# Block transposes on VectorE in place of TensorE turns, and diagonal score blocks masked apart, in a one-core transformer layer

## The chip, the cores and the metric

The kernel runs on one core of one Trainium2 chip. A time is device microseconds (us) of one execution; less is better. The core has five engines with a queue each, run in order and joined by semaphores: TensorE (PE; PEld are its weight loads), VectorE (DVE), ScalarE (ACT), GpSimd (POOL) and SyncE (SP, which here only issues DMAs). SBUF is the memory of 128 partitions beside the engines; PSUM has 8 banks of 128 partitions by 512 float32 and takes what TensorE computes.

## The reference

Two sequences of 1024 tokens. Each token's row of 256 numbers is taken from a table; attention and a feed-forward part follow, each added to its input:

```
h = W[x]
qkv = layernorm(h) @ Wqkv.T + b            # 16 heads of 16 numbers
c = q
for _ in range(3):                         # k and v stay, the context is the next query
    c = softmax(c @ (k/4).T + mask) @ v    # mask: -10000 above the diagonal
h = h + c @ out_w.T + out_b
h = h + sum_e (layernorm(h) @ w1[e]) @ w2[e]    # 8 experts
```

## The kernel before

Ahead of attention the kernel gathers the rows, normalises, projects q, k and v, and multiplies each expert's two matrices into one sum `w12` (the expert stage, in the order of `EXPERT_PLAN`). q and k are kept in DRAM as three bf16 parts each (high, middle, low) that together hold a float32.

Attention runs in 24 steps: 3 rounds of 8 (2 sequences by 4 groups of 4 heads). A step computes the scores twice.

- Row scores (`row_scores`, L989 to L1000), "natural": 128 queries on the partitions, keys along the row. They only serve the maximum of each row, and are computed one step ahead. They come in 38 units (`NAT`), word `A` of the order; a unit fills one of three PSUM banks, and TensorE may fill a bank again when the unit three before is used (`nat_used`). VectorE reduces each unit (`row_max`, L820), and at the end of either half of the units it takes the final negated maximum (`finish_max`, L827). On the diagonal block TensorE adds a second matmul (L999) of two constant matrices, which puts -10000 above the diagonal.
- The negated maximum is split in three bf16 parts on GpSimd (`split_max`), turned by TensorE (L1033, words `max0` and `max1`), copied by ScalarE and put by DMA as three more rows under the queries.
- Key scores (`key_scores`, L1012), word `B`: keys on the partitions, queries along the row, the maximum already subtracted. ScalarE takes the exponential (L676), GpSimd zeroes what lies above the diagonal (L570), and TensorE multiplies with the values (`values`, L1027, word `V`), the four heads beside each other on 32 partitions each, into one bank for half the queries (T=0, then T=1). Column 16 of the values is one, so that the sum of the exponentials comes with them.
- The context. Words `copy0` and `copy1` copy the value bank to `cT` on ScalarE (L657). Words `ctx0` and `ctx1` turn it on TensorE by four 128x128 transposes (L1044) into the bank `misc`, and VectorE divides (L834, L839) into `cn`. `copy0` is of the step itself; `copy1`, `ctx0` and `ctx1` are of the step before.
- In the first two rounds (16 steps have such a split) the context becomes three bf16 parts: `hi` and `mid` on ScalarE, `rest` and `low` on GpSimd. Words `qt0` and `qt1` turn them on TensorE (L1055), ScalarE copies them out (L695, L697), and SP writes them to `q_parts`. In the last round the context itself goes to DRAM.

What each engine issues, and in which order, is a list written out by hand, which all engines walk. Each has its own action for a word, or none:

```
    A A
    B B A A B B V
    B A A B max1 V A B B A copy1
    B ctx0 A B A V ctx1
    B A A B V hi A
    B B V B A A rest B V copy0 A A
```

and seven more lines of the kind. The first two `V` belong to the step before; V0 is the third. So a wait of one instruction holds back everything later on its engine.

After the last step the tail (`TAIL`) brings the contexts back from DRAM into `cx`, turns them on TensorE ("ctx"), multiplies with the output matrix ("out", L1086), adds, normalises ("norm", L1078) and multiplies with `w12` ("ffn", L1086). Its first eight units stand inside the last step, which has no row scores to compute.

Of the kernel before, what the change touches and what calls it, by code (L numbers as in the profile page):

```python
# [28 lines left out]
ALU = mybir.AluOpType  # L29
AX = mybir.AxisListType  # L30
# [4 lines left out]
P = 128  # L35
# [21 lines left out]
NAT = []  # L57
for _i in range(TB):
    for _c in range(1 if _i < 4 else 2):
        _w = P * (_i + 1) if _i < 4 else (512 if _c == 0 else P * (_i - 3))  # L60
        _nh = 4 if _w == 128 else 2 if _w == 256 else 1
        for _h in range(0, HG, _nh):
            NAT.append((_i, _c, list(range(_h, _h + _nh)), 512 * _c, _w, _i < 4 or _c == 1))
NN = len(NAT)

# [22 lines left out]
RING3 = 3  # L88

# [46 lines left out]
NAT_HALF = sum(c[0] < 4 for c in NAT)  # L136


def plan_experts():
# [7 lines left out]
    for kind, e in order:  # L147
        for part in range(4):
# [6 lines left out]
    plan.insert(plan.index(("mul", NEXP - 1, 2)), ("max",))  # L155
# [8 lines left out]
TAIL = [(kind, a) for kind in ("ctx", "out") for a in range(4)]  # L164
TAIL_AT = dict(zip((0, 2, 5, 8, 14, 19, 24, 29), range(len(TAIL))))
TAIL_FIRST = len(TAIL)
TAIL += [("norm", 0), ("norm", 1), ("ctx", 4), ("ctx", 5), ("norm", 2), ("norm", 3), ("ffn", 0), ("out", 4), ("out", 5),
         ("ctx", 6), ("ctx", 7), ("ffn", 1), ("out", 6), ("out", 7), ("ffn", 2), ("ffn", 3),
         ("norm", 4), ("norm", 5), ("ffn", 4), ("ffn", 5), ("norm", 6), ("norm", 7), ("ffn", 6), ("ffn", 7)]
TAIL_BANK = [3 + u % 3 if u < TAIL_FIRST else (3, 4, 5, 0, 1, 2)[(u - TAIL_FIRST) % 6] for u in range(len(TAIL))]  # L170
TAIL_BY_ACT = [u >= TAIL_FIRST and kind in ("ctx", "norm") for u, (kind, _) in enumerate(TAIL)]
# [4 lines left out]
CWRITES = 3  # L176
# [35 lines left out]
def layer(nc, x, tok_w, wqkv, bqkv, out_w, out_b, w1, w2, out):  # L212
    with ExitStack() as ctx:
# [10 lines left out]
        c_d = nc.dram_tensor("context", [BG, P, TB * GW], F32, kind="Internal").ap()  # L224
# [14 lines left out]
        owp = sb("owp", [P, 2, D], F32)  # L239
# [11 lines left out]
        mask_l = sb("mask_l", [P, P], BF16)  # L251
        mask_r = sb("mask_r", [P, P], BF16)
# [12 lines left out]
        mx = sb("mx", [P, HG, TB, 2], F32)  # L265
# [4 lines left out]
        cT = sb("cT", [P, 2, 512], F32)  # L270
        rden = sb("rden", [P, 16], F32)
        cn = sb("cn", [P, TB, HD, HG], F32)
        crest = sb("crest", [P, TB, GW], F32)
        qn = sb("qn", [P, TB, 3, GW], BF16)
        qT1 = sb("qT1", [P, S], BF16)
        qT2 = sb("qT2", [GW, S], BF16)
# [23 lines left out]
        owp_ready = sem("owp_ready")  # L300
# [13 lines left out]
        nat_ready, nat_used = sem("nat_ready"), sem("nat_used")  # L314
        max_neg, max_split = sem("max_neg"), sem("max_split")
# [52 lines left out]
        def _(sp):  # L368
# [54 lines left out]
            def load_contexts(steps, *counts):  # L423


                for u, count in enumerate(counts):
                    sp.wait_ge(scratch[u], WBASE + 16 * CWRITES * count)
# [734 lines left out]
```

## Time and profile before

| | |
|---|---|
| Three timed runs | 959.64, 960.0 and 961.54 us, median 960.0 |
| The profiled execution | 962.62 us, of which the span of its instructions 960.9 |
| PE busy | 904.9 us (94%), 6626 instructions |
| DVE busy | 684.6 us (71%), 1253 |
| ACT busy | 618.5 us (64%), 1236 |
| POOL busy | 244.9 us (25%), 460 |
| Mean granted TensorE clock | 0.98 of full |

Busy is the time in which at least one instruction of the engine runs. The span has a start (gather, projections) up to about 114 us, the expert stage up to about 188, the 24 steps, and a tail from about 927. Matmuls overlap each other: what one costs beside others is the distance between two starts, not its own duration. An instruction's row may be merged with the following ones of the same kind (x2, x5).

### The profile page before, as it was taken

To read this page: it belongs to the slowest core of one execution; us is meant where nothing else is said; L and a number is where in the kernel's file an instruction comes from. 1 tells how busy PE (TensorE), PEld (TensorE's weight loads), DVE (VectorE), ACT (ScalarE), POOL (GpSimd) and SP (SyncE) were. 2 spreads that over 40 slices of the span, in tenths; PEclk is the share of its full clock that TensorE was granted. 3 is DMA by queue.
4 is the path that set the end of the run, shared out by engine and by line. 5 is a ranking of instruction groups with operands and counts; after the bars stand their busy time and mean duration, and the time that the engine had idled before them with its cause. 6 is when DMAs were issued, how large, how long until landed. Compare 5 with 4: busy or idle time off the path is not lost.

```text
span 960.9 us, 18297 instructions
## 1 busy us (share of the span) xinstructions
PE 904.9 (94%) x6626; PEld 456.9 (48%) x6626; DVE 684.6 (71%) x1253; ACT 618.5 (64%) x1236; POOL 244.9 (25%) x460
## 2 busy tenths in 40 slices
PE   3986777999999999999999999999999999999998
PEld 3743655744444444444444444444443444434456
DVE  2387203688778877788778877788778887888545
ACT  3254410167788778787788777787786776767651
POOL 6413200013222322223222322223221122111210
PEclk9997878999999999999999999999999999999999
DMA  8385799164357543664356644665346644462102
GB/s 273 133 246 157 197 189 217 45 88 59 73 83 107 78 73 65 104 105 61 72 82 107 92 60 74 94 106 67 74 73 101 100 59 73 71 100 57 45 24 76
DMA packets 61377, 95.13 MB, mean 99 GB/s; under 512 B 20436, under 2 KB 46312, under 8 KB 58984
## 3 DMA queue, kind: packets, MB, share of 16 engines
q1 hardware_dynamic: 54632, 75.09, 45.2%
q0 software_dynamic: 4032, 14.68, 5.7%
q10 hardware_dynamic: 2624, 4.19, 1.3%
q8 instruction: 53, 0.87, 0.4%
q14 instruction: 36, 0.29, 0.1%
HBM read 72.36 MB, written 20.71 MB: 97 GB/s over the span
## 4 chain that ended last, share of the span: by engine, by line
PE 85%; DMA 4%; DVE 4%; ACT 3%; issue 2%; SPq 1%; POOL 0%; ACTq 0%; DVEq 0%; POOLq 0%
PE ps L1027 23%; PE ps L1012 21%; PE ps L996 21%; PE ps L936 5%; PE ps L999 5%; DMA work<-in_L_ffn_w 3%; PE ps L1086 3%; PE ps L1044 2%; PE ps L1055 2%; DVE qst L768 1%; PE ps L1033 1%; ACT qst L624 1%; DVE hn L741 1%; PE ps L921 1%; PE ps L976 1%
## 5 line engine op out<-in xcount | busy, mean ns | idle before, releaser
L820 DVE TENSOR_REDUCE mx<-ps 128x1 f32<-128x512 f32 (+3 forms) x912 | 553.2, 656 | 155.4 <-PE ps L996 91.4
L676 ACT ACTIVATE work<-ps 128x512 f32<-128x512 f32 (+1 forms) x960 | 484.5, 557 | 182.4 <-PE ps L1012 178.2
L996 PE MATMUL ps<-kst,qst 96*128 96x512 bf16 (+3 forms) x1152 | 320.5, 329 | 0.9 <-issue 0.9
L1012 PE MATMUL ps<-qst,kst 99*128 99x512 bf16 (+3 forms) x1152 | 308.8, 327 | 1.2 <-ACT work L676 0.8
L1027 PE MATMUL ps<-work,vst 128*32 128x512 f32 (+3 forms) x2304 | 245.5, 498 | 0.8 <-ACT cT L657 0.4
L570 POOL TENSOR_SCALAR_AFFINE_SELECT work<-work 128x512 f32<-128x512 f32 x192 | 122.1, 636 | 448.9 <-ACT work L676 448.9
L996 PEld LDWEIGHTS ps<-kst,qst 96*128 96x128 bf16 x1152 | 112.2, 98 | 127.8 <-DVE mx L820 67.0
L1012 PEld LDWEIGHTS ps<-qst,kst 99*128 99x128 bf16 x1152 | 101.4, 98 | 136.3 <-ACT work L676 84.4
L999 PE MATMUL ps<-mask_r,mask_l 128*128 128x128 bf16 x768 | 148.5, 220 | 0.0
L999 PEld LDWEIGHTS ps<-mask_r,mask_l 128*128 128x128 bf16 x768 | 75.6, 98 | 22.8 <-issue 0.3
L1027 PEld LDWEIGHTS ps<-work,vst 128*32 128x32 f32 x2304 | 45.4, 107 | 83.7 <-issue 55.7
L936 PE MATMUL ps<-work 128*128 128x256 f32 x256 | 64.5, 406 | 13.1 <-issue 13.1
L936 PEld LDWEIGHTS ps<-work 128*128 128x128 f32 x256 | 51.6, 206 | 22.1 <-issue 13.9
L598 ACT COPY work<-ps 128x512 f32<-128x512 f32 x32 | 18.3, 589 | 65.1 <-PE ps L921 64.5
L976 PE MATMUL ps<-xT,wT 128*128 128x512 f32 x64 | 31.3, 645 | 11.0 <-ACT xT L632 11.0
L780 DVE TENSOR_TENSOR w<-w,ps 128x512 f32<-128x512 f32 x8 | 5.5, 688 | 45.5 <-PE ps L936 45.5
L579 POOL TENSOR_TENSOR qn<-crest,qn 128x512 bf16<-128x512 f32 x16 | 18.5, 1156 | 63.3 <-ACT qn L691 63.3
L839 DVE TENSOR_TENSOR cn<-ps,rden 128x256 f32<-128x256 f32 x48 | 30.7, 640 | 1.7
L921 PE MATMUL ps<-identf,work 128*128 128x128 f32 x128 | 22.5, 342 | 9.5 <-DMA work<-in_L_ffn_w 6.0
L1044 PEld LDWEIGHTS ps<-identf,cT 128*128 128x128 f32 x192 | 21.2, 140 | 20.6 <-issue 19.3
L1044 PE MATMUL ps<-identf,cT 128*128 128x128 f32 x192 | 30.2, 279 | 0.7 <-ACT cT L657 0.7
L657 ACT COPY cT<-ps 128x512 f32<-128x512 f32 x48 | 28.2, 587 | 0.0
(93 smaller groups left out, 526.3 us busy)
## 6 DMA issues: line engine op xcount, KB each, us to landing
qst<-q_parts SPq DMA_DIRECT2D x144, 128.0 KB, 6.5
kst<-k_parts SPq DMA_DIRECT2D x144, 128.0 KB, 6.9
work<-in_L_ffn_w POOLq DMA_DIRECT2D x12, 1024.0 KB, 13.4
vst<-v_ones SPq DMA_DIRECT2D x24, 512.0 KB, 10.6
q_parts<-qT SPq DMA_DIRECT2D x48, 128.0 KB, 3.5
work<-in_L_ffn_w ACTq DMA_DIRECT2D x4, 1024.0 KB, 8.8
v_ones<-vt SPq DMA_DIRECT2D x16, 256.0 KB, 3.7
q_parts<-qst SPq DMA_DIRECT2D x16, 192.0 KB, 2.8
```

What stands on the lines that cost most here:

```text
L570: pool.affine_select(out=v, in_=v, compare_op=ALU.is_ge, fill=0.0, base=0, pattern=[[0, HG], [1, P]], channel_multiplier=-1).then_inc(mask ...
L676: act.activation(dst, src, ACT.Exp).then_inc(exp_done, 1)
L820: dve.tensor_reduce(mx[:, heads[0]:heads[-1] + 1, i, half], src, AX.X, ALU.max).then_inc(nat_used, 1)
L839: dve.tensor_tensor(cn[:, 4 * T:4 * T + 4].rearrange("p j d h -> p j h d"), tile[:, :, :, 0:HD], rden[:].rearrange("p (j h) -> p j h", j=4 ...
L921: last = pe.transpose(ps[:, (4 * e + part) % 3, at:at + P], w1b[:, r, kc, P * k:P * (k + 1)], identf[:])
L936: last = pe.matmul(ps[:, W_BANK[r], m * D:(m + 1) * D], w1T[:, r, k, m * P:(m + 1) * P], w2b[:, r, k, :], start=(k == 0), stop=(k == 7))
L976: last = pe.matmul(bank, wT[:, kc, a * P:(a + 1) * P], xT[:, kc, 512 * c:512 * c + 512], start=(kc == 0), stop=(kc == 1))
L996: last = pe.matmul(o, qst[0:KS, s.u, q0:q0 + P], kst[0:KS, s.u, S * a + k0:S * a + k0 + w], start=True, stop=not diag)
L999: last = pe.matmul(o[:, w - P:w], mask_l[:], mask_r[:], start=False, stop=True)
L1012: last = pe.matmul(ps[:, ST_BANK + s.bank(NC, ch), x_h * w:(x_h + 1) * w], kst[0:KM, s.u, S * a + P * j:S * a + P * (j + 1)], qst[0:KM, s. ...
L1027: last = pe.matmul(ps[32 * a:32 * a + 32, PV_BANK, off:off + w], vst[:, s.u, j, a, :], prob[:, qd % 3, a * pitch:a * pitch + w], start=(j ...
L1044: last = pe.transpose(misc[:, P * j:P * (j + 1)], cT[:, T, P * j:P * (j + 1)], identf[:])
```

## The change

Four things change together.

- The row scores' diagonal blocks become units of their own: eight `diagonal(i)` units of 4 heads by 128 columns, and the rest of each row in `row_units(i)`. There are 38 units still, of which 8 are diagonal; TensorE's matmuls for them become 72 of 48 a step, over the same columns, and the mask matmuls go.
- A diagonal unit is copied by ScalarE to SBUF (`dg`, a ring of four), masked there by GpSimd and reduced by VectorE six units later (`DIAG_AT`). TensorE may fill its bank again after the copy.
- `copy0` and `copy1` move from ScalarE to VectorE, which transposes the bank in 32x32 blocks into `cT`. This takes the place of copy and TensorE turn; the division now reads SBUF. `qt0` and `qt1` become VectorE block transposes too, of the high and middle parts together (1024 columns) and of the low part (512), with no copy by ScalarE.
- In the last round VectorE transposes the context (`turn_last`, at word `qt0`), and eight DMAs put it straight into `xT`, where the output product reads it. The tail's "ctx" units, and the way through DRAM, go.

In the expert stage ScalarE, GpSimd and VectorE now walk `EXPERT_PLAN` too, so that diagonal copies, masks and maxima, and the weights' loads on GpSimd, take their places in it.

```diff
+def row_units(i):
+    units = []
+    for c, w in ((0, min(P * i, 512)), (1, P * i - 512)):
+        if w > 0:
+            nh = 4 if w == 128 else 2 if w == 256 else 1
+            units += [(i, c, list(range(h, h + nh)), 512 * c, w, False) for h in range(0, HG, nh)]
+    return units
+def diagonal(i):
+    return (i, 2, list(range(HG)), P * i, P, True)
+NAT = [diagonal(0), diagonal(1)] + row_units(1) + [diagonal(2), diagonal(3)] + row_units(2) + row_units(3)
+for _i in (4, 6):
+    NAT += [diagonal(_i)] + row_units(_i) + [diagonal(_i + 1)] + row_units(_i + 1)
...
+DIAG_AT = {min(k + 6, NAT_HALF - 1 if k < NAT_HALF else NN): k for k in range(NN) if NAT[k][5]}
...
@@ SP
+                sp.wait_ge(ctx_turned, s.n - (STEPS - BG) + 1)
+                b, g = s.n % BG // GROUPS, s.n % GROUPS
+                for a in range(HG):
+                    for T in range(2):
+                        row = GW * (g % 2) + HD * a
+                        col = S * b + 512 * T
+                        sp.dma_start(xT[row:row + HD, g // 2, col:col + 512],
+                                     ctxT[32 * a + HD * T:32 * a + HD * (T + 1), :]).then_inc(scratch[s.u], 16)
...
+                    sp.wait_ge(q_rows, 2 * c.n + 4)
+                    for a in range(HG):
+                        sp.dma_start(q_d[at].rearrange("x T (d h) t -> h (T d) x t", h=HG)[a],
+                                     qT[32 * a:32 * a + 32]).then_inc(scratch[c.u], 16)
...
@@ GpSimd
+            def mask_diagonal(s, c):
+                d = DIAG_TO[c]
+                wait_alone(pool, diag_copied, ND * s.n + d + 1, pool_tally)
+                pool.affine_select(out=dg[:, d % 4], in_=dg[:, d % 4], compare_op=ALU.is_ge, fill=NEG, base=0,
+                                   pattern=[[0, HG], [-1, P]], channel_multiplier=1).then_inc(diag_masked, 1)
...
@@ ScalarE
-            def copy_context(s, T):
-                act.wait_ge(prob_used, NQ * s.n + (4 if T == 0 else NQ))
-                act.copy(cT[:, T, :], ps[:, PV_BANK, :]).then_inc(pv_copied, 1)
...
+            def copy_diagonal(s, c):
+                d = DIAG_TO[c]
+                act.wait_ge(nat_ready, NN * s.n + c + 1)
+                if not (isinstance(s.n, int) and ND * s.n + d < 4):
+                    act.wait_ge(diag_max, ND * s.n + d - 3)
+                act.copy(dg[:, d % 4].rearrange("p h c -> p (h c)"), ps[:, NAT_BANK + s.bank(NN, c), :]).then_inc(diag_copied, 1)
...
@@ VectorE
+            def diagonal_max(s, c):
+                i, d = NAT[c][0], DIAG_TO[c]
+                dve.wait_ge(diag_masked, ND * s.n + d + 1)
+                dve.tensor_reduce(mx[:, :, i, 2], dg[:, d % 4], AX.X, ALU.max).then_inc(diag_max, 1)
+            def rows(s, c):
+                if not NAT[c][5]:
+                    row_max(s, c)
+                if c in DIAG_AT:
+                    diagonal_max(s, DIAG_AT[c])
+                if c in (NAT_HALF - 1, NN - 1):
+                    finish_max(s, c // (NN - 1))
...
+            def turn_context(s, T):
+                dve.wait_ge(prob_used, NQ * s.n + (4 if T == 0 else NQ))
+                if not (isinstance(s.n, int) and s.n == 0):
+                    dve.wait_ge(ctx_ready, 2 * s.n)
+                dve.transpose(cT[:, T].rearrange("p k c -> p (k c)"), ps[:, PV_BANK, :]).then_inc(pv_copied, 1)
...
+                dve.tensor_tensor(cn[:, :, T, :], cT[:, T, :, 0:HD], rden[:, T].unsqueeze(2).broadcast_to([P, 16, HD]),
+                                  ALU.mult).then_inc(ctx_ready, 1)
...
+            def turn_parts(s, lo):
+                if lo:
+                    dve.wait_ge(split_pool, 2 * s.n + 2)
+                    dve.transpose(qT[:, 2], qn[:, 2].rearrange("p k T d -> p (k T d)")).then_inc(q_rows, 1)
+                    return
+                dve.wait_ge(split_act, 2 * s.n + 2)
...
+            def turn_last(s):
...
+                dve.transpose(ctxT[:], cn[:].rearrange("p k T d -> p (k T d)")).then_inc(ctx_turned, 1)
...
+            divide(last_step, 0, False)
             tail_norm(0)
+            turn_context(last_step, 1)
+            divide(last_step, 1, False)
+            turn_last(last_step)
             tail_norm(1)
...
@@ TensorE
+                    p, back = (s.n, c - 3) if c >= 3 else (s.n - 1, NN + c - 3)
+                    if NAT[back][5]:
+                        pe.wait_ge(diag_copied, ND * p + DIAG_TO[back + 1])
+                    else:
+                        pe.wait_ge(nat_used, (NN - ND) * p + back + 1 - DIAG_TO[back + 1])
...
-                    if diag:
-                        last = pe.matmul(o[:, w - P:w], mask_l[:], mask_r[:], start=False, stop=True)
...
-                    if what == "ctx" and has_ctx:
-                        turn_context(c, at[0])
-                    if what == "qt" and has_split:
-                        turn_queries(c, at[0])
```

## Rows read from the trace of the kernel before

**Rows 1.** Windows: stretch, its length, busy us (instructions) of PE, PEld, DVE, ACT, POOL; clock; DMA.

```profile
503.42:534.17 30.75, 30.75 (x251) 13.77 (x251) 24.79 (x45) 24.06 (x49) 8.93 (x19) 1.00 0.51 84
748.57:778.51 29.94, 29.90 (x235) 12.69 (x234) 24.68 (x45) 21.16 (x45) 6.70 (x17) 1.00 0.53 81
```

**Rows 2.** The page's chain that ended last, shares of the span by line.

```profile
PE ps L1027 23%; PE ps L1012 21%; PE ps L996 21%; PE ps L936 5%; PE ps L999 5%; DMA work<-in_L_ffn_w 3%; PE ps L1086 3%; PE ps L1044 2%; PE ps L1055 2%; DVE qst L768 1%; PE ps L1033 1%; ACT qst L624 1%; DVE hn L741 1%; PE ps L921 1%; PE ps L976 1%
```

**Rows 3.** Timeline of TensorE in one step: start, duration, engine, line, instruction, shapes, count.

```profile
505.01 0.60 PE L1044 MATMUL ps<-identf,cT 128*128 128x128 f32 x4
505.44 0.38 PE L996 MATMUL ps<-kst,qst 96*128 96x512 bf16 x1
...
512.12 0.22 PE L999 MATMUL ps<-mask_r,mask_l 128*128 128x128 bf16 x1
512.18 0.22 PE L996 MATMUL ps<-kst,qst 96*128 96x128 bf16 x1
...
516.93 0.61 PE L1055 MATMUL ps<-identb,qn 128*128 128x128 bf16 x8
517.37 0.60 PE L1012 MATMUL ps<-qst,kst 99*128 99x512 bf16 x2
```

**Rows 4.** Groups by line and shape: count | busy us, mean ns | idle before, releasers.

```profile
L999 PE MATMUL ps<-mask_r,mask_l 128*128 128x128 bf16 x768 | 148.5, 220 | 0.0
L570 POOL TENSOR_SCALAR_AFFINE_SELECT work<-work 128x512 f32<-128x512 f32 x192 | 122.1, 636 | 448.9 <-ACT work L676 448.9
L657 ACT COPY cT<-ps 128x512 f32<-128x512 f32 x48 | 28.2, 587 | 0.0
L851 DVE COPY xT<-ps 128x512 f32<-128x512 f32 x4 | 2.8, 689 | 1.9 <-PE ps L1078 1.8
```

**Rows 5.** Timeline of VectorE in that step, with idle time before and what ended it.

```profile
503.14 1.02 DVE L820 TENSOR_REDUCE mx<-ps 128x1 f32<-128x384 f32 x2 [0.48 <-PE ps L999]
505.65 0.26 DVE L834 RECIPROCAL rden<-ps 128x16 f32<-128x16 f32 x1
506.40 1.28 DVE L820 TENSOR_REDUCE mx<-ps 128x1 f32<-128x512 f32 x2
514.92 3.08 DVE L820 TENSOR_REDUCE mx<-ps 128x1 f32<-128x512 f32 x5 [0.30 <-PE ps L996]
```

**Rows 6.** Timeline of TensorE from the step before's last product to V0.

```profile
503.59 0.43 PE L1027 MATMUL ps<-work,vst 128*32 128x128 f32 x8
503.95 0.34 PE L996 MATMUL ps<-kst,qst 96*128 96x384 bf16 x1
...
506.31 1.06 PE L1027 MATMUL ps<-work,vst 128*32 128x512 f32 x8
```

**Rows 7.** Timeline of the SP queue in that step, one DMA issue.

```profile
506.06 0.53 SPq L406 DMA_DIRECT2D qst<-q_parts  x1
```

**Rows 8.** Timeline of the tail: last value product, first normalisation, output product.

```profile
926.90 0.42 PE L1027 MATMUL ps<-work,vst 128*32 128x128 f32 x8 [0.35 <-POOL work L570]
927.73 1.38 DVE L741 TENSOR_SCALAR work<-h,mv,rstd 128x256 f32<-128x256 f32 x4
934.09 3.62 PE L1086 MATMUL ps<-woT,xT 128*128 128x256 f32 x16
```

**Rows 9.** The page's DMA issues: count, KB each, us to landing.

```profile
q_parts<-qT SPq DMA_DIRECT2D x48, 128.0 KB, 3.5
```

**Rows 10.** Timeline of VectorE and GpSimd in the projections.

```profile
75.53 0.68 DVE L768 TENSOR_TENSOR qst<-qst 128x512 f32<-128x512 f32 x1
75.75 9.16 POOL L532 TENSOR_TENSOR h<-h,bias_o 128x4096 f32<-128x4096 f32 x1 [24.99 <-issue]
76.41 9.05 DVE L768 TENSOR_TENSOR qst<-qst 128x512 f32<-128x512 f32 x1 [0.20 <-ACT qst L639]
```

**Rows 11.** Timeline of TensorE in the expert stage.

```profile
119.58 3.67 PE L921 MATMUL ps<-identf,work 128*128 128x128 f32 x16 [3.00 <-DMA work<-in_L_ffn_w]
```

**Rows 12.** Window about that wait, columns as in the first group (clock is third from last).

```profile
118.62:125.45 6.83, 5.87 (x22) 5.42 (x23) 0.00 (x0) 2.35 (x4) 0.70 (x1) 0.50 1.03 161
```

More of the change, by code:

```diff
@@ L54 @@
 ROW_LOW = -3.0e38
[L57 to L63, printed above, removed]
+def row_units(i):
[10 more added lines that the diff above has]
+    NAT += [diagonal(_i)] + row_units(_i) + [diagonal(_i + 1)] + row_units(_i + 1)
 NN = len(NAT)
+ND = sum(c[5] for c in NAT)
+DIAG_TO = [sum(c[5] for c in NAT[:k]) for k in range(NN + 1)]
 QUADS = []
@@ L88 @@
 RING3 = 3
+NAT_HALF = sum(c[0] < 4 for c in NAT)
+DIAG_AT = {min(k + 6, NAT_HALF - 1 if k < NAT_HALF else NN): k for k in range(NN) if NAT[k][5]}
+FIRST_ROWS = next(k for k in range(NN) if not NAT[k][5])
 ORDER = """
@@ L135 @@
 PLAN = plan_step()
-NAT_HALF = sum(c[0] < 4 for c in NAT)
 def plan_experts():
@@ L561, in step @@
                 for what, *at in PLAN:
+                    if what == "nat" and has_next and NAT[at[0]][5]:
+                        mask_diagonal(s.add(1), at[0])
                     if what == "parts" and has_next:
@@ L644, in _ @@
                     make_mid(x_n - 1)
-            for e in range(2, NEXP):
-                w_copies(e, e % 2)
             def tail_roots(n, count):
@@ L701, in step @@
                         copy_max(s, 1)
+            for what, at, *part in EXPERT_PLAN:
+                if what == "turn":
+                    w_copy(at, at % 2, part[0])
+                if what == "nat" and NAT[at][5]:
+                    copy_diagonal(Step(0, 0), at)
             copy_max(Step(0, 0), 0)
@@ L756, in _ @@
             dve.wait_ge(in_w, 16 * 10)
-            for o in range(2):
-                last = dve.tensor_copy(owp[:, o, :].rearrange("p (g d h) -> p g d h", d=HD, h=HG),
-                                       own[:, o, :].rearrange("p (g h d) -> p g d h", d=HD, h=HG))
-            last.then_inc(owp_ready, 1)
             dve.wait_ge(in_b, 16 * 2)
@@ L877, in step @@
                     if what == "nat" and has_next:
[L878 to L880 removed]
+                        rows(s.add(1), at[0])
+                    if what == "copy" and (at[0] == 0 or has_ctx):
+                        turn_context(s if at[0] == 0 else s.add(-1), at[0])
                     if what == "ctx" and has_ctx:
[L882 to L884 removed]
+                        divide(s.add(-1), at[0], has_split)
+                    if what == "qt" and has_split:
+                        turn_parts(s.add(-1), at[0])
+                    if what == "qt" and at[0] == 0 and has_ctx and not has_split:
+                        turn_last(s.add(-1))
+            for what, at, *part in EXPERT_PLAN:
                 if what == "nat":
[L886 to L888 removed]
+                    rows(Step(0, 0), at)
                 if what == "mul" and part[0] == 3:
```

238 lines of the change are left out of this document (85 added, 153 removed).

## The prediction

> **What bounds the kernel now.** First the windows: of one attention step with a query split and of one without. In both TensorE (PE) is busy for practically the whole stretch (30.75 of 30.75 us, 29.90 of 29.94), VectorE (DVE) for 24.8, ScalarE (ACT) for 24.1 or 21.2, GpSimd (POOL) for 8.9 or 6.7, and the granted clock is 1.00 [rows 1]. Then the chain that ended last: mask matmuls (L999) 5% of it, turns of the context (L1044) 2%, turns of the queries (L1055) 2%, on TensorE, all of which the change takes away [rows 2]. So TensorE is the bound and the change relieves it. The question is what is late next: VectorE, with 6 us to spare per step, gets the turns, and its place in the order matters more than its sum.
>
> **What TensorE gives up.** A matmul's own duration overlaps with its neighbours, so I price by the distance from one start to the next. A 128-column matmul beside a mask takes 0.06 us [rows 3]; 768 masks over 24 steps are 32 a step [rows 4], so 1.9 us. One context turn takes 0.43 us (505.01 to 505.44), two 0.86; one query turn 0.44 (516.93 to 517.37), two 0.88 in the 16 steps that split [rows 3]. That is 3.6 us. By the chain's shares (48 us in 24 steps, 19 in 24, 19 in 16) it is 2.0 + 0.8 + 1.2 = 4.0 [rows 2]. The 24 additional row-score matmuls per step move the same columns (18,432 before and after); for their separate starts I take 0.1 off. I take 3.7 us for a split step and 2.7 for another. The floor, were nothing else late, is 960.9 − 16×3.7 − 8×2.7 = 880 us.
>
> **What VectorE gets.** It makes 38 maxima per step before and after, over the same elements: 8 of them now read masked copies in SBUF. In a run of five, each takes (3.08 − 0.68)/4 = 0.60 us; a 384-wide one 1.02 − 0.55 = 0.47; one division (reciprocal and product) 0.75, from 505.65 to 506.40 [rows 5]. No VectorE block transpose is in this trace. From below: a 512-element one costs no less than the 0.47 of the 384-wide reduction; from above, two passes, 2×0.60 or 1.2. I take the nearest row, a 512-column copy from PSUM, 0.69 to its end [rows 4] and 0.60 to the next start. The Trainium skill ("VectorE: DVE Perf Modes", The three transpose paths) gives 311 ns for a 128-column bf16 block transpose; with one column a cycle that would be an estimate of 0.71 us here, no trace of before showing either, and would add 0.02 us a transpose. In a split step there are two fp32 ones (1.2), one of 1024 bf16 columns (two lots of 512 less a start: 1.1) and one of 512 (0.6): 2.9 us. VectorE's sum becomes 22×0.60 + 8×0.47 + 8×0.60 + 2×0.75 + 0.4 + 2.9 = 26.6 us, against TensorE's 30.75 − 3.7 = 27.05. Two engines so equally loaded, with three banks between them, don't both run full, so I follow the order.
>
> **Where VectorE is late.** (a) The first value product of a step (V0, j=0) may overwrite the value bank only after `copy1`. Before, ScalarE copies it (0.59 [rows 4]) in its own queue. Now VectorE transposes it, and queued ahead are row unit 6, diagonal 0, unit 7 and diagonal 1. From the start of the last product of the step before (503.59) to V0 (506.31) TensorE takes 2.72 us [rows 6]; without a context turn (0.43), four masks (0.24) and 256 columns (0.11) it arrives after 1.94. VectorE gets unit 6 at about 0.36 + 0.22 = 0.6 (503.59 to 503.95, and two 256-wide matmuls), then needs 0.60 + 0.60 + 0.47 + 0.60 + 0.69 = 2.96: done at 3.6, seen at 3.7. TensorE waits 1.8 us, in every step that has a context; its whole queue, key scores and row scores too, waits behind V0. (b) At `copy0` VectorE still has a unit to reduce when TensorE ends V3; 0.60 + 0.69 against TensorE's units 15, D16, two key chunks and 17 (1.1 us) and a lag carried from (a): 0.4 us. (c) In split steps, VectorE has unit 21, a diagonal, the 1024-column transpose and unit 23 (0.60 + 0.60 + 1.1 + 0.60 = 2.9) before TensorE may fill 23's bank again; TensorE has 3.1 us of work, but VectorE arrives about 1 us late: 1.0 us. So 3.2 us comes back of 3.7, and 2.2 of 2.7.
>
> **What is covered.** ScalarE: eight copies at most 0.59 each, less two context copies, and in split steps less the two query copies: 24.1 + 4.7 − 1.2 and less again, under 28 of 30 us; it has only small lags. GpSimd: eight selects of 0.64 [rows 4], 8.9 + 5.1 = 14 of 30; diagonals have five units' time. If that cover is gone, a late mask delays VectorE by up to 0.64 a piece, which I leave to the range. SP has idle stretches between its loads; four query writes in place of three cost one more issue of 0.53 [rows 7].
>
> **Ends.** Step 0 has no context: −1.9 + 0.4 = −1.5. The last step has no masks, loses two context turns and four of the tail's (6×0.43): −2.6. In the expert stage the masks lie beside waits for weights: 0 (from −1.9 if they did not). In the tail the last transposes come on VectorE after the normalisation that begins at 927.73 and lasts 1.38, so from 929.1: 0.69 + 0.75 + 0.69, then eight DMA issues at about 0.45 (the nearest is 0.53) and a landing (3.5 for query parts) [rows 7 to 9]: 937 to 939, while the output product now starts at 934.09; less two transposes and a copy that no longer stand between the products: +3.
>
> **Sum.** Split: 16×(−3.7 + 3.2) = −8.0. Others: 6×(−2.7 + 2.2) = −3.0. Ends: −1.5 − 2.6 + 3 = −1.1. Total −12.1, so span 948.8, and 950.5 for the profiled execution's 962.62. That execution is 0.27% above the median of 960.0; on the median's scale, 948 us.
>
> **Rivals.**
> TensorE stays the bound. VectorE finishes its backlog earlier than I walked it (SBUF maxima shorter, masks in time), and half of the stalls vanish: 16×1.6 + 6×1.1 = 32 us less, 916. For it: VectorE idles 6 us a step now [rows 1]; against: the four things ahead of `copy1` stand in program order.
> Transposes at half rate (slower). One mechanism: an fp32 block transpose takes two passes, 1.2 us. At `copy1` and `copy0` TensorE waits 0.53 more each: 23×1.06 = 24 us, 972; with the bf16 ones too, 16×1.6 = 26 more, 998. It decides from about 0.95 us per transpose, where 46 of them eat 12 us. No row speaks for or against.
> The product of a division is locked out by GpSimd. Its two inputs are now both in SBUF. Beside GpSimd's 9.16 us addition a VectorE product of two SBUF operands took 9.05 us, and 0.68 just before [rows 10]. Around lines 3 to 5 of the order, eight selects (5.1 us) fall in about 9 us, so a product waits 0.57×0.32 = 0.18 us on average, 0.64 at worst: 46×0.18 = 8 us, 956; worst 29, 977. The Trainium skill ("SBUF — State Buffer", Who interferes with whom) has the rule: a VectorE instruction with two SBUF inputs blocks against a GpSimd one that reads SBUF. By that rule the trace's 9.05 is expected, and a reduction with one SBUF input is not hit.
> The clock falls. After a wait of 3.00 us [rows 11] the granted clock was 0.50 (1.2 of 2.4 GHz) for 6.83 us [rows 12]. The new wait before V0 is 1.8; in the steps of before there is none near that. If each step lost 3.4 us: 23×3.4 = 78, 1026.
>
> **How the numbers follow.** Forecast 0.46 (own range 936 to 960); TensorE stays the bound 0.17; half rate 0.20; lockout 0.12; clock 0.05. The range from 908 (a bit below the second case, towards the 880 floor) to 980 (first half-rate price and worst lockout) leaves out the 998 and the clock. A change under 0.2% (958.1 to 961.9) cannot be told from none. Faster: 0.39 of the forecast, 0.17, and 0.04 of the lockout: 0.60; same 0.07 + 0.03 = 0.10; slower 0.30.
>
> **What would show it.** Step length about 30.25 with a split and 29.4 without; a TensorE wait of some 1.8 us before V0 ended by the VectorE transpose; smaller ones before V4 and around unit 26; VectorE busy over 26 us in a step; fp32 transposes near 0.69. I am wrong if that wait is under 0.8, if transposes exceed 0.95, or if a clock below 1.00 shows in the steps.

## The result, and the profile of the changed kernel

The changed kernel takes 974.43 us (median of 4 runs, 973.39 to 978.22) beside 959.82 for the kernel before on the same chip: a ratio of 1.016, 95% interval 1.013 to 1.019. It is slower by 1.6%, where 948 us were forecast. Its profiled execution took 973.39 us, with a span of 971.7, which stands against 960.9 before and 948.8 forecast.

The windows of one split step and one non-split step of the changed kernel, columns as in [rows 1]:

```profile
506.00:536.85 30.85, 28.15 (x219) 10.48 (x218) 26.46 (x49) 24.48 (x54) 13.72 (x27) 1.00 0.55 82
846.60:876.90 30.30, 27.96 (x219) 10.48 (x218) 25.41 (x48) 23.42 (x52) 11.43 (x25) 1.00 0.54 80
```

TensorE, which was busy all of a step, now is not: its work went down, and the step is no shorter (30.89 us against 30.75 with a split, 30.35 against 29.94 without, each from one `max1` turn to the next). VectorE is at 26.46 us, as the prediction's 26.6 said. The chain that ended last, on the page of the changed kernel, says the same of the whole span, where [rows 2] had almost nothing but TensorE:

```profile
PE 59%; ACT 16%; DVE 12%; issue 6%; DMA 3%; POOL 2%; SPq 1%; ACTq 0%; POOLq 0%; DVEq 0%
PE ps L1075 19%; PE ps L1046 15%; PE ps L1060 14%; ACT work L676 9%; PE ps L982 6%; DVE mx L823 4%; ACT dg L684 4%; PE ps L1108 3%; DMA work<-in_L_ffn_w 2%; DVE qT L879 2%; DVE mx L829 1%; POOL work L566 1%; DVE qst L771 1%; PE ps L967 1%; ACT qst L631 1%
```

The mask matmuls and turns are gone from it. In their place stand ScalarE's exponential (L676) and diagonal copy (L684), and VectorE's maxima (L823, L829) and query transposes (L879). The groups by line and shape give the prices that the trace of before could not show [rows 4]:

```profile
L684 ACT COPY dg<-ps 128x512 f32<-128x512 f32 x192 | 114.7, 611 | 43.9 <-PE ps L1046 43.8
L550 POOL TENSOR_SCALAR_AFFINE_SELECT dg<-dg 128x512 f32<-128x512 f32 x192 | 119.6, 634 | 284.8 <-ACT dg L684 283.8
L854 DVE STREAM_TRANSPOSE cT<-ps 128x512 f32<-128x512 f32 x48 | 33.9, 707 | 3.5 <-PE ps L1075 3.4
L867 DVE TENSOR_TENSOR cn<-cT,rden 128x256 f32<-128x256 f32 x48 | 20.6, 429 | 1.7
L879 DVE STREAM_TRANSPOSE qT<-qn 128x1024 bf16<-128x1024 bf16 x16 | 19.8, 1235 | 0.0
L874 DVE STREAM_TRANSPOSE qT<-qn 128x512 bf16<-128x512 bf16 x16 | 11.1, 692 | 0.0
```

Now where a split step stops TensorE. The timeline of VectorE at the start of a step, and below it TensorE's around V0:

```profile
506.92 0.69 DVE L823 TENSOR_REDUCE mx<-ps 128x2 f32<-128x512 f32 x1 [0.32 <-PE ps L1046]
507.53 0.68 DVE L829 TENSOR_REDUCE mx<-dg 128x4 f32<-128x512 f32 x1
508.12 0.55 DVE L823 TENSOR_REDUCE mx<-ps 128x1 f32<-128x384 f32 x1
508.59 0.68 DVE L829 TENSOR_REDUCE mx<-dg 128x4 f32<-128x512 f32 x1
509.18 0.71 DVE L854 STREAM_TRANSPOSE cT<-ps 128x512 f32<-128x512 f32 x1
```

```profile
508.07 0.33 PE L1046 MATMUL ps<-kst,qst 96*128 96x384 bf16 x1
510.03 1.06 PE L1075 MATMUL ps<-work,vst 128*32 128x512 f32 x8 [1.63 <-POOL work L566]
...
522.95 0.39 PE L1046 MATMUL ps<-kst,qst 96*128 96x512 bf16 x1 [0.27 <-DVE mx L823]
523.55 0.39 PE L1046 MATMUL ps<-kst,qst 96*128 96x256 bf16 x2 [0.21 <-DVE mx L823]
```

The four maxima that the prediction listed stand ahead of the transpose, in its order; the transpose ends at 509.89 and V0 starts at 510.03. The row names GpSimd's mask as the releaser, but V0 waits for several semaphores, and the transpose is the one that ends 0.14 us before it. Measured from start to start, less what the same pair takes without a wait, V0's wait is 1.70 us. The others in this step: 0.18 before V4 (516.56); 0.43 and 0.38 about unit 26 (522.95 and 523.55); and three that the prediction does not have, 0.21, 0.22 and 0.54 (507.42, 520.33, 535.09), each a key chunk that waits for ScalarE. The largest, on ScalarE and on TensorE:

```profile
533.46 1.07 ACT L684 COPY dg<-ps 128x512 f32<-128x512 f32 x2
534.40 1.12 ACT L676 ACTIVATE work<-ps 128x512 f32<-128x512 f32 x2
```

```profile
534.33 0.38 PE L1060 MATMUL ps<-qst,kst 99*128 99x512 bf16 x1
535.09 0.39 PE L1060 MATMUL ps<-qst,kst 99*128 99x512 bf16 x1 [0.38 <-ACT work L676]
```

Two diagonal copies stand together, ahead of the exponentials that free the key chunks' banks. A diagonal copy stands ahead of the 0.21 too (506.28 in ScalarE's queue); ahead of the 0.22 there are only exponentials, one behind the other. The seven waits make 3.66 us, and 30.89 − 3.66 = 27.23 us of work against 30.75 before: TensorE gave up 3.5 us a step and got 3.7 back as waits.

### The profile page after: what moved, and what is told of

The parts are those of the page before. It is cut to its first block, busy times and chain, and to the rows that moved or that the text cites. A ratio compares the mean times of both kernels' runs of the same rounds, so it can differ in the third digit from the quotient of the medians.

```text
span 971.7 us, 18012 instructions
## 1 busy us (share of the span) xinstructions
PE 852.8 (88%) x5954; PEld 386.3 (40%) x5954; DVE 717.0 (74%) x1335; ACT 644.1 (66%) x1344; POOL 359.7 (37%) x648
## 4 chain that ended last, share of the span: by engine, by line
PE 59%; ACT 16%; DVE 12%; issue 6%; DMA 3%; POOL 2%; SPq 1%; ACTq 0%; POOLq 0%; DVEq 0%
PE ps L1075 19%; PE ps L1046 15%; PE ps L1060 14%; ACT work L676 9%; PE ps L982 6%; DVE mx L823 4%; ACT dg L684 4%; PE ps L1108 3%; DMA work<-in_L_ffn_w 2%; DVE qT L879 2%; DVE mx L829 1%; POOL work L566 1%; DVE qst L771 1%; PE ps L967 1%; ACT qst L631 1%
## 5 line engine op out<-in xcount | busy, mean ns | idle before, releaser
L676 ACT ACTIVATE work<-ps 128x512 f32<-128x512 f32 (+1 forms) x960 | 487.6, 574 | 157.1 <-PE ps L1060 155.6
L823 DVE TENSOR_REDUCE mx<-ps 128x1 f32<-128x512 f32 (+2 forms) x720 | 432.9, 644 | 136.6 <-PE ps L1046 136.6
L1060 PE MATMUL ps<-qst,kst 99*128 99x512 bf16 (+3 forms) x1152 | 314.2, 331 | 13.8 <-ACT work L676 11.0
L1046 PE MATMUL ps<-kst,qst 96*128 96x128 bf16 (+3 forms) x1728 | 306.6, 276 | 9.7 <-DVE mx L823 8.1
L550 POOL TENSOR_SCALAR_AFFINE_SELECT dg<-dg 128x512 f32<-128x512 f32 x192 | 119.6, 634 | 284.8 <-ACT dg L684 283.8
L1046 PEld LDWEIGHTS ps<-kst,qst 96*128 96x128 bf16 x1728 | 132.0, 98 | 181.7 <-DVE mx L823 104.1
L684 ACT COPY dg<-ps 128x512 f32<-128x512 f32 x192 | 114.7, 611 | 43.9 <-PE ps L1046 43.8
L829 DVE TENSOR_REDUCE mx<-dg 128x4 f32<-128x512 f32 x192 | 129.5, 675 | 0.0
L854 DVE STREAM_TRANSPOSE cT<-ps 128x512 f32<-128x512 f32 x48 | 33.9, 707 | 3.5 <-PE ps L1075 3.4
L895 DVE TENSOR_TENSOR h<-h,ps 128x512 f32<-128x512 f32 x16 | 10.6, 685 | 21.5 <-PE ps L1108 21.4
L1022 PEld LDWEIGHTS ps<-xT,wT 128*128 128x128 f32 x64 | 12.9, 207 | 27.7 <-issue 15.3
## 6 DMA issues: line engine op xcount, KB each, us to landing
vst<-v_ones SPq DMA_DIRECT2D x24, 512.0 KB, 10.8
```

Source lines behind the costliest of these rows:

```text
L550: pool.affine_select(out=dg[:, d % 4], in_=dg[:, d % 4], compare_op=ALU.is_ge, fill=NEG, base=0, pattern=[[0, HG], [-1, P]], channel_multi ...
L676: act.activation(dst, src, ACT.Exp).then_inc(exp_done, 1)
L684: act.copy(dg[:, d % 4].rearrange("p h c -> p (h c)"), ps[:, NAT_BANK + s.bank(NN, c), :]).then_inc(diag_copied, 1)
L823: dve.tensor_reduce(mx[:, heads[0]:heads[-1] + 1, i, half], src, AX.X, ALU.max).then_inc(nat_used, 1)
L829: dve.tensor_reduce(mx[:, :, i, 2], dg[:, d % 4], AX.X, ALU.max).then_inc(diag_max, 1)
L854: dve.transpose(cT[:, T].rearrange("p k c -> p (k c)"), ps[:, PV_BANK, :]).then_inc(pv_copied, 1)
```

## The experiments

Theory at first: the loss is in the order of VectorE's work about `copy1` (the wait at V0). Rival: other waits take its place.

**1. The diagonal maxima behind the transpose.**

```diff
-DIAG_AT = {min(k + 6, NAT_HALF - 1 if k < NAT_HALF else NN): k for k in range(NN) if NAT[k][5]}
+DIAG_AT = {8: [0], 9: [1], 10: [3, 4], 17: [11], 22: [16], 28: [22], 35: [29]}
```

> The changed kernel, with the maxima of the first two masked diagonals taken by VectorE two units later, behind the transpose at copy1 (units 8 and 9, not 6 and 7), and the next two together at unit 10. The same instructions. My theory: TensorE's wait before V0 (1.7 us in each step) is for VectorE's transpose, which stands behind those two maxima (2 x 0.6 us): the wait falls to about 0.5 us, the step from 30.89 to 29.7-29.9, the total from 974 to about 950. Rival 1: the wait is for GpSimd's mask of the probabilities, as the profile names it (L566, 36.7 us in 23 waits): wait and total stay (974). Rival 2: VectorE's sum of work binds, so the wait only moves: step within 0.2 of 30.89.

Measured: 978.11 us (975.34 to 980.83), ratio 1.017 [1.012, 1.023]; a split step 31.11. V0's wait fell from 1.70 to 0.5 us and the step became longer. TensorE's timeline shows where it went:

```profile
513.14 0.64 PE L1075 MATMUL ps<-work,vst 128*32 128x512 f32 x4 [0.44 <-DVE cT L854]
...
519.17 0.39 PE L1046 MATMUL ps<-kst,qst 96*128 96x512 bf16 x1 [0.66 <-DVE mx L823]
519.77 0.40 PE L1046 MATMUL ps<-kst,qst 96*128 96x128 bf16 x4 [0.21 <-DVE mx L823]
...
521.08 0.64 PE L1075 MATMUL ps<-work,vst 128*32 128x512 f32 x4 [0.26 <-DVE cT L854]
```

Behind V3, row units now wait for banks that VectorE has not emptied: the maxima that no longer stand before V0 stand there. The theory of one badly placed wait fell; a wait taken away at one place comes back at the next.

**2. The diagonal blocks of the first half apart**, so that no two of ScalarE's copies stand together; the maxima stay behind the transpose, as in the first run.

```diff
-NAT = [diagonal(0), diagonal(1)] + row_units(1) + [diagonal(2), diagonal(3)] + row_units(2) + row_units(3)
+NAT = [diagonal(0)] + row_units(1) + [diagonal(1)] + row_units(2)[:1] + [diagonal(2)] + row_units(2)[1:] + [diagonal(3)] + row_units(3)
...
+DIAG_AT = {8: [0], 9: [2], 10: [4, 6], 17: [11], 22: [16], 28: [22], 35: [29]}
```

> As the one before (maxima behind copy1), and the first four diagonal units are spread among the short row units (positions 0, 2, 4, 6 in place of 0, 1, 3, 4), so that ScalarE's copies don't stand in a pair before the first exponentials. My theory: beside V0's wait (to about 0.4 us) the wait for ScalarE at the fourth key chunk (0.54 us) falls to about 0.1: step about 29.0, total about 930. If only VectorE's place mattered: as the run before, about 950. If VectorE's sum binds: step above 30.5.

Measured: 966.02 us (961.46 to 968.76), ratio 1.004 [1.002, 1.007]; a split step 30.60. The 0.54 at the key chunk and the wait at V0 are gone; 0.53 stands before another key chunk instead, with another copy ahead of its exponentials (533.69 on ScalarE). Waits behind V3 (0.84, 0.38, 0.33), as in the first run, and those about unit 26 (0.43, 0.38) stay, so the step is 0.5 us shorter than in the first run, by V0's wait, and the kernel still no faster than before: a split step gains 0.15 us (30.60 against 30.75), one without a split loses 0.12 (30.06 against 29.94), and three steps are 1.2 to 1.5 us longer with a clock fall.

**3 and 4. Either part alone.** The third keeps the masks as matmuls and the rows as before, with all transposes on VectorE; the fourth is the kernel before with the diagonal blocks as units of their own, in the changed kernel's rows, and with context and queries still turned by TensorE.

```diff
 (3, against the changed kernel; `NAT` as before it)
-                                     kst[0:KS, s.u, S * a + k0:S * a + k0 + w], start=True, stop=True)
+                                     kst[0:KS, s.u, S * a + k0:S * a + k0 + w], start=True, stop=c not in MASKED)
+                    if c in MASKED:
+                        last = pe.matmul(o[:, w - P:w], mask_l[:], mask_r[:], start=False, stop=True)
...
 (4, against the kernel before)
+NAT = [diagonal(0), diagonal(1)] + row_units(1) + [diagonal(2), diagonal(3)] + row_units(2) + row_units(3)
+for _i in (4, 6):
+    NAT += [diagonal(_i)] + row_units(_i) + [diagonal(_i + 1)] + row_units(_i + 1)
...
+                act.copy(dg[:, d % 4].rearrange("p h c -> p (h c)"), ps[:, NAT_BANK + s.bank(NN, c), :]).then_inc(diag_copied, 1)
```

> The changed kernel with the diagonal part undone: row units and mask matmuls as before the change, VectorE block transposes kept. My theory: with no masked maxima ahead of copy1 the transpose is in time; TensorE gives up 1.75 us per split step (context and query turns), about 0.8 comes back where VectorE lags in the later half: step about 29.9 split and 29.2 without, total 940-945. Rival: the transposes on VectorE are themselves what loses, wherever they stand: not faster than the 960 of before.

> The kernel before the change with the diagonal part alone: diagonal units copied by ScalarE, masked by GpSimd, no mask matmuls; the turns of context and queries stay on TensorE, their copies on ScalarE. My theory: TensorE gives up 1.8 us per step, about 0.9 comes back as waits for ScalarE (which now has diagonal copies and context and query copies), none for VectorE before V0: step about 29.9, total about 940-945. Rival: the copies on ScalarE are what loses: not faster than the 960 of before.

Measured: 951.67 us (949.51 to 953.19), ratio 0.989 [0.985, 0.994], for the transposes alone; 953.74 us (951.2 to 955.64), ratio 0.993 [0.990, 0.995], for the diagonal blocks alone. Windows of one split step of each, the transposes first:

```profile
497.56:527.73 30.17, 29.30 (x228) 11.81 (x227) 26.91 (x49) 21.31 (x45) 9.12 (x19) 1.00 0.57 84
```

```profile
500.37:530.60 30.23, 29.43 (x244) 12.65 (x243) 24.32 (x45) 26.75 (x58) 14.01 (x28) 1.00 0.55 85
```

Each part alone is faster, by some 0.55 us a split step; both together are slower. Alone, each leaves TensorE some 29.0 us of work (the step less its waits) beside 26.9 and 24.3 of VectorE. The transposes alone wait 0.58 us at V0. The diagonal blocks alone don't wait there; their largest wait on VectorE, 0.45, is behind V0, at the second context turn:

```profile
503.19 1.06 PE L1076 MATMUL ps<-work,vst 128*32 128x512 f32 x8
504.63 0.63 PE L1093 MATMUL ps<-identf,cT 128*128 128x128 f32 x4 [0.37 <-DVE cn L890]
```

With both parts V0 waits 1.70: TensorE arrives earlier (no masks, no turn) and VectorE later (maxima and a transpose). So neither part is bad; they do not add up in this order.

**5 and 6. The query transposes late, and all of it late.** Rows of VectorE showed 3.9 us idle where one step passes into the next (0.81 + 1.25 + 1.82), in the changed kernel's timeline:

```profile
529.66 1.62 DVE L823 TENSOR_REDUCE mx<-ps 128x1 f32<-128x512 f32 x3 [0.81 <-PE ps L1046]
...
534.29 0.69 DVE L823 TENSOR_REDUCE mx<-ps 128x4 f32<-128x512 f32 x1 [1.25 <-PE ps L1046]
536.80 0.69 DVE L823 TENSOR_REDUCE mx<-ps 128x2 f32<-128x512 f32 x1 [1.82 <-PE ps L1046]
```

So work of VectorE was moved there: in the fifth run the query transposes (and SP's load of the first maxima ahead of the query writes), in the sixth the diagonal maxima of the second half too, with the rows of the second run.

```diff
-    B A low parts0 B A B qt0 B
-    B A A V B A A A B qt1 B A
+    B A low parts0 B A B last B
+    B A A V B A A A B B A
...
-    B V B parts1
+    B V B parts1 qt0 qt1
...
 (the sixth run, against the second)
-DIAG_AT = {8: [0], 9: [2], 10: [4, 6], 17: [11], 22: [16], 28: [22], 35: [29]}
+DIAG_AT = {8: [0], 9: [2], 10: [4, 6], 33: [11], 34: [16], 35: [22], 36: [29]}
```

> The changed kernel with VectorE's query transposes (1.24 and 0.69 us) moved from the middle of the step (qt0, qt1) behind its last maximum; SP sends the first maxima ahead of the query writes. Same instructions. The run with later maxima let the wait before V0 fall as I said, but the time came back behind V3, so my first theory (V0's order alone) fell. New theory: VectorE works without a pause from the first row units behind V-1 to about unit 32 (some 22 us of the step) and that stretch sets the step, while it idles 4.2 us around the step's turn. Then 1.7 us out of the stretch shorten a split step by 1.3 to 1.7 (30.89 to about 29.3), steps without a split stay at 30.35, total about 950. Rival, single waits: only the wait around unit 26 (0.8 us) goes, 30.1, total 961. Rival, sum of work: nothing changes.

> All placements together: diagonal units spread, the first half's diagonal maxima behind copy1, the second half's at units 33 to 36, and the query transposes behind the last maximum. VectorE's unbroken stretch theory: 1.7 + 1.8 us leave the stretch, the step falls from the spread kernel's 30.60 to 28.0-28.6 (then TensorE's 27.1 and some waits for ScalarE bind), 28.3 without a split, total 918-928, better than the kernel before. If VectorE's sum (26.6) with its handovers binds: step above 30.

Measured: 968.34 us (965.35 to 972.76), ratio 1.008 [1.006, 1.011], for the fifth; 986.45 us (984.86 to 988.12), ratio 1.027 [1.022, 1.031], for the sixth. In the fifth an undisturbed split step is 30.21 us: the waits about unit 26 went but for 0.15, and nothing else, which is what single waits would give and not what a whole stretch with slack would. The sixth is the worst of all kernels here (31.45 a step): waits of 0.84, 0.38 and 0.33 us stay behind V3, where row units crowd, and three new ones (0.38, 0.39, 0.84) stand at the end of the step, where VectorE now has too much. Its forecast missed by some 60 us. What had to move, it seemed, was not VectorE's additional work alone but the row units too, against the key chunks; the ninth run tests it.

The fifth also shows the clock. In every third split step the granted clock is 0.50 (the lower of its two levels, 1.2 of 2.4 GHz) for 3.4 us; windows of the stretch before and of such a one:

```profile
504.60:508.01 3.41, 1.75 (x13) 0.74 (x12) 3.10 (x6) 2.50 (x7) 2.41 (x4) 0.99 0.06 11
508.01:511.43 3.42, 3.42 (x21) 1.31 (x25) 3.35 (x8) 0.77 (x2) 0.00 (x0) 0.51 1.04 153
```

The fall begins as V0 starts after its wait of 1.7 us, and makes that step 1.5 us longer.

**7 and 8. Less of one engine's work.** The seventh takes each diagonal maximum over only the first 32 keys of each head, a quarter of the block; the eighth copies only that quarter on ScalarE. Both leave out the rest of the diagonal blocks' scores.

```diff
 (7)
-                dve.tensor_reduce(mx[:, :, i, 2], dg[:, d % 4], AX.X, ALU.max).then_inc(diag_max, 1)
+                dve.tensor_reduce(mx[:, :, i, 2], dg[:, d % 4, :, 0:32], AX.X, ALU.max).then_inc(diag_max, 1)
 (8)
-                act.copy(dg[:, d % 4].rearrange("p h c -> p (h c)"), ps[:, NAT_BANK + s.bank(NN, c), :]).then_inc(diag_copied, 1)
+                act.copy(dg[:, d % 4, :, 0:32], ps[:, NAT_BANK + s.bank(NN, c), :].rearrange("p (h c) -> p h c", h=HG)[:, :, 0:32]).then_inc(diag_copied, 1)
```

> The changed kernel, where each diagonal maximum reads only the first 32 keys of each head's block (128 of 512 elements), so part of the row maximum is left out. Each of the 8 maxima is 0.4 us shorter, 7 of them lie in VectorE's unbroken stretch. Stretch theory: the step falls by 2.3 to 2.8 us, 30.89 to 28.1-28.6. Order-at-V0 theory: only the two ahead of copy1 count, 0.8 us: 30.1. If ScalarE or GpSimd binds: no change.

> The changed kernel, where ScalarE copies only the first 32 keys of each head's diagonal block (128 of 512 elements; the rest of the ring holds zeros, so part of the maximum is left out). Eight copies are about 0.3 us shorter each. Theory: of ScalarE's waits only the one at the fourth key chunk (0.54 us), where VectorE idles, adds to the step: 30.89 to about 30.35. The other two (0.21 and 0.22 us) lie beside VectorE's stretch and hide. Rival, ScalarE's load binds the step: it falls by 1 us or more. Rival, these waits are covered anyway: no change.

Measured: 942.76 us (941.68 to 943.84), ratio 0.982 [0.976, 0.987], for thin maxima; 966.93 us (964.05 to 967.29), ratio 1.007 [1.004, 1.009], for thin copies. Some 3.2 us less of VectorE's work give 1.31 us a step (29.58), and V0's wait stays at 0.9. Some 2.7 us less of ScalarE's give 0.54 (30.35). VectorE's amount costs more than ScalarE's, and even three microseconds less of it leave waits of 2 us and more in the step. The seventh came out between its theories, and closer to that of single waits. With thin copies the waits of 0.54 and 0.21 are gone; the 0.22 is still there, so it isn't the copies'; and V0 waits longer by what TensorE no longer loses ahead of it, 1.91 us, here with VectorE's transpose named as the releaser:

```profile
506.56 1.07 PE L1076 MATMUL ps<-work,vst 128*32 128x512 f32 x8 [1.84 <-DVE cT L855]
```

Even with thin copies the kernel is 0.7% slower than before, with a clock fall in six of its steps: the copies are not the whole loss.

**9, 10 and 11. Another order of the step.** The ninth is the changed kernel with nothing altered but the hand-written order and the list of the diagonal maxima, both rewritten so that VectorE's work (its durations above) and TensorE's run level in every stretch. The tenth has the rows of the second run and an order of its own; the eleventh is the third run's kernel in such an order.

```diff
 (9, against the changed kernel; the order begins)
-    A A
-    B B A A B B V
-    B A A B max1 V A B B A copy1
-    B ctx0 A B A V ctx1
...
+    ctx0 A A B A V A V copy1 A A B A B A B B A A max1 ctx1 B A B B A V hi B A B
+    B V B A B B B V A A B rest B A V B copy0 B A mid B A A low V B qt0 B A A B A
...
+DIAG_AT = {9: [0], 10: [1, 3, 4], 21: [11], 28: [16], 31: [22], 37: [29]}
...
 (10: the rows of the second run; the order begins)
+    B B A A B V ctx0 B V copy1 B A A A max1 B B B A A V A B A B B A V ctx1 B A A
...
+DIAG_AT = {4: [0], 6: [2, 4], 10: [6], 15: [11], 20: [16], 33: [22], 36: [29]}
...
 (11: the third run's kernel; the order begins)
+    A B A A B A V B B A A max1 V B copy1 A A B B A B V ctx0 A ctx1 B B B hi A V
```

> The changed kernel with nothing altered but the written order of a step and the units behind which the eight diagonal maxima stand: every instruction, its size and its engine stay. The row units and key chunks are spread so that VectorE's 26.6 us (the sum of its rows) lie beside TensorE's 27.1 us in every stretch, and the transposes of the context, of the query parts and the diagonal maxima lie apart. Theory (the gain of 3.6 us a split step is there, and the old order gives it back as waits, because it asks more of VectorE than of TensorE in its lines 3 to 7 and leaves VectorE idle for 4.2 us at the step's turn): the waits of 3.76 us a step go but for small ones, a step takes 27.0 to 27.6 us in place of 30.9, and the time is 885 to 905 us. Rival 1 (VectorE and TensorE are too evenly loaded for any fixed order with a ring of three banks, waits of 2 us and more stay): a step of 29 to 30 us, 935 to 955 us. Rival 2 (the clock: a busier step or a new wait lets the granted clock fall to 0.50 in many steps): steps of 27 us among steps 1.5 us longer, 900 to 930 us.

> As the run before, with the rows of the first half also in another order (the four diagonal blocks apart, so that no two copies of ScalarE stand side by side) and an order of the step written for that. Theory: the wait of 0.54 us at the fourth key chunk is gone as well and the order has more slack: a step of 26.8 to 27.4 us, 880 to 900 us, 0 to 8 us under the run before. Rival 1 (evenly loaded engines can't be kept apart by any order): 29 to 30 us a step, 935 to 955 us. Rival 2 (clock falls): 900 to 930 us.

> The kernel that has the transposes on VectorE alone (masks added by matmuls as before the change), with its step in an order written in the same way. Theory: TensorE has some 28.2 us of work in a split step there (30.75 less the turns' 1.7 to 1.8 and less the waits), so the reorder takes the step from 30.0 to 28.3 to 28.7 us and the time from 951.7 to 912 to 922 us; it then stays 15 to 35 us above the reordered kernel with both parts, which shows that the diagonal part does pay in an order that fits. Rival (the diagonal part is a loss in any order, since its reads wait on two more engines): this kernel is the fastest of the three, 905 to 925 us, with the other two at 935 us or more.

Measured, beside 961.11 us for the kernel before: the ninth 891.36 us (890.41 to 895.29), ratio 0.928 [0.925, 0.931]; the tenth 880.81 us (879.81 to 883.24), ratio 0.916 [0.913, 0.919]; the eleventh 922.26 us (920.1 to 923.25), ratio 0.959 [0.956, 0.962]. Windows of one split step, in that order:

```profile
469.75:497.06 27.31, 27.30 (x220) 11.10 (x219) 26.61 (x49) 24.52 (x54) 14.06 (x27) 1.00 0.59 93
```

```profile
465.19:492.18 26.99, 26.99 (x220) 10.92 (x218) 26.67 (x49) 24.18 (x54) 13.99 (x27) 1.00 0.60 94
```

```profile
481.48:510.20 28.72, 28.72 (x228) 11.92 (x226) 26.83 (x49) 21.08 (x45) 8.90 (x18) 1.00 0.55 89
```

With the same instructions as the changed kernel, the ninth is 83 us faster than it (974.43 to 891.36; 8.5%). In the tenth TensorE is busy for all 26.99 us and VectorE for 26.67: 99%, side by side. On its page the chain is TensorE again, 84% of the span:

```profile
PE 84%; DVE 4%; ACT 4%; DMA 4%; issue 3%; SPq 1%; POOL 0%; ACTq 0%; DVEq 0%; POOLq 0%
PE ps L1066 25%; PE ps L1051 23%; PE ps L1037 23%; PE ps L973 6%; PE ps L1099 3%; DMA work<-in_L_ffn_w 2%; DVE qst L762 1%; PE ps L958 1%; ACT qst L622 1%; DVE hn L739 1%; PE ps L1072 1%; PE ps L1013 1%; DMA qst<-mrow 1%; SPq L376 1%; ACT work L667 1%
```

That settles the cause: TensorE's gain was there (30.75 − 27.31 = 3.44 us a split step with the changed kernel's own instructions, 3.76 in the tenth run), and the order written for the old balance gave it back as waits. Which of the many moves in the new order did most is not separated. The eleventh, with the masks as matmuls, is bound by TensorE too, at 28.72, and 30.9 us slower than the ninth: once the order fits, the diagonal part pays. The rival, that engines so evenly loaded can't be kept apart by any order, fell. The tenth is faster than both kernels of this study, 8.4% under the kernel before. No other order of the kernel before was run; its TensorE had no idle time in a split step to give back [rows 1].

## Why the prediction was wrong

The forecast was 12.1 us of span less, measured were 10.8 more: 22.9 apart. By its own sum (in us, measured less forecast): 16 split steps 16×(30.89 − 30.25) = 10.2; five others 5×(30.35 − 29.44) = 4.6, where 29.44 is 29.94 less the 0.5 of its sum, and the sixth 0.3; steps with a clock fall 4.5; the first step, n=0, 3.0; the end behind the last turn of a maximum 2.1; an earlier first such turn, 196.27 in place of 198.04, −1.8. Together 22.9.

- **What bounds the kernel now**: right for the kernel before. TensorE alone bound its steps.
- **What TensorE gives up**: right. 3.7 us were forecast; 3.5 come out of the waits of the changed kernel, 3.76 of the tenth run, in which nothing waits. The floor of 880 us for the span is close to the tenth run's 879.9 partly by luck: its 22 steps between the first and the last `max1` turn give 76.2 us (behind the step n=0), an earlier first turn 3.9 and the step n=0 1.0, where the floor counts 24 steps and no start.
- **What VectorE gets**: right in price. The fp32 transpose is 707 ns, where 0.69 was taken for one to its end, and the bf16 ones 1235 and 692 ns. The Trainium skill ("VectorE: DVE Perf Modes", The three transpose paths), by which one column a cycle was estimated at 0.71, agrees with these rows. The sum is right too: 26.46 us busy in the traced step for 26.6. But the sentence drawn from it, that two engines so equally loaded "don't both run full", fell: in the tenth run they do.
- **Where VectorE is late**: right in place, and the sum a little high: 1.70 for 1.8 at V0 (1.91 with the 0.21 that TensorE loses just ahead of it), 0.18 for 0.4 at V4, 0.81 for 1.0 about unit 26; 2.69 or 2.90 against 3.2.
- **What is covered**: this is the step that failed. ScalarE's copies were compared by its sum ("under 28 of 30 us; it has only small lags"), never placed in its queue, and its waits put at nothing. TensorE waits for ScalarE 0.21 + 0.22 + 0.54 = 0.97 us in each split step. The 0.21 lies ahead of V0 and costs nothing: with thin copies V0 waits that much longer. The step pays the other 0.76. The 0.54 is that of two copies ahead of exponentials that free a key chunk's bank: with thin copies it is gone and the step 0.54 shorter. The 0.22 is not of the copies: with thin ones it stays, and the third run, which has none, waits 0.19 at such a place. So a split step has 3.66 us of waits for 3.2 forecast, and with 3.5 for 3.7 given up it comes out 0.64 over. In the other steps the same three waits are there beside 1.70, 0.18 and 0.27, 3.12 in place of the 2.2 forecast: all of the 0.91 by which they missed. Over the 21 steps of the two first terms ScalarE's 0.76 is 16 us, by this sum enough to turn −12.1 into a loss. That sum is an account of where the time stands, not of what another copy would save: the ninth run leaves every copy as it is and is 83 us faster.
- **Ends**: step 0 was to gain 1.5 us and lost 1.55 (28.66 to 30.21). The granted clock is 0.50 from 194.4 to 201.2 us, at its start; the run with the transposes alone has no fall there and keeps 28.66, that with the diagonal blocks alone has one (from 196.6) and takes 30.06. How much of it the clock alone costs no run separates. The tail's +3 was about right: from the start of the last value product to the end it takes 36.1 us, before 33.8, and only where the transposes are on VectorE. The last step's −2.6 did not come: 29.2 us from the last turn of a maximum to that product before, 29.4 after, 27.1 in the tenth run. There too the gain went into waits.
- **Rivals**: half rate did not come (707 ns, not 1.2 us). The lockout is there, and the changed kernel hardly meets it: 47 of its 48 products begin clear of GpSimd's selects and take 0.42 to 0.43 us (640 ns on average before, with one input in PSUM), and the one that begins inside a select takes 0.62. That is the timing of this order and not something that the prediction had foreseen. In the second run 23 of 48 begin inside a select and take 0.74 on average, in the sixth 45 of 48 and 0.59. The clock fell, but in three of the steps behind n=0, 1.5 us each, not 3.4 in all, and once at the start of n=0. Of the three signs of being wrong that the prediction named, this one came: a clock below 1.00 in the steps. That TensorE stays the bound did not happen here, and did in the ninth and tenth runs, beyond the 916 us it was given. The 0.30 given to a slower kernel stood on half rate, lockout and clock; what made it slower was mostly none of them.

The lockout in the second run, VectorE's row and then GpSimd's:

```profile
507.31 0.74 DVE L867 TENSOR_TENSOR cn<-cT,rden 128x256 f32<-128x256 f32 x1
```

```profile
507.14 0.63 POOL L550 TENSOR_SCALAR_AFFINE_SELECT dg<-dg 128x512 f32<-128x512 f32 x1 [0.92 <-ACT dg L684]
507.73 0.82 POOL L566 TENSOR_SCALAR_AFFINE_SELECT work<-work 128x512 f32<-128x512 f32 x1
```

The product ends 0.28 us after the first select, and the second select, which begins inside the product, takes 0.82 in place of 0.63.

What the prediction's working lacked as a whole: it walked three waits and added them up. The first run showed that such waits are not terms of a sum: when one is taken away, others come in its place. The kernel's two full engines were sized right to 0.1 us (27.05 and 26.6 forecast; 26.99 and 26.67 in the tenth run), and most of the forecast's error was in how the order spends them.

## What to carry to other kernels

When a change takes work from a full engine and gives some to a nearly full one, an order written for the old balance can give the gain back as waits (1.1% was left of the transposes alone, less than nothing of both parts); rewrite the order, with measured durations, before judging the change. Walk every engine that frees a bank through its queue, the one with spare time too: a sum below the step's length says nothing of a copy that stands ahead of the work which a full engine waits for. And test the parts apart: two parts that gain alone and lose together pointed here to the order, not to a price.

## What the runs showed of the hardware

- VectorE's transpose of 512 fp32 columns from PSUM takes about as long as its reduction of as many (707 ns; 0.68 to 0.69 us in the timelines above). 512 bf16 columns, read from SBUF, take 692 ns and 1024 take 1235: next to nothing is won by the narrower type.
- Two engines that hand each other work through three banks were busy for 100% and 99% of a step (tenth run).
- A VectorE product of two SBUF operands that begins while a GpSimd select runs ends 0.28 us after that select: 0.74 us on average in the second run's 23 such products, where those that begin clear take 0.42 to 0.43. With one operand in PSUM (the kernel before) no product showed it: 0.65 us on average beside a select, 0.64 clear.
- Behind the step n=0 the granted clock fell to 0.50 inside steps of kernels whose TensorE waited much (3 steps of the changed kernel; 1, 3, 6, 2 and 6 in the first, second, fifth, sixth and eighth run), in none of the kernel before nor of the third, fourth, seventh, ninth, tenth and eleventh, though the seventh has waits of 2 us a step. The wait at V0 alone does not decide it: it is about 1.7 us in all those steps of the changed kernel and of the fifth run, with falls in three and six of them, and gone in the second run, with three. What decides stays open.
